# Rewriting the first and last dense stage of a four-layer graph network kernel

## What was changed

Both stages now take 512 rows (four tiles) at a step, 98 steps, with the steps written out instead of looped.

First stage: x plus the bias of block one is summed in PSUM by an identity matmul and a bf16 bias matmul (before: a GpSimd addition); likewise x, the product and both biases of block two (before: GpSimd and VectorE additions). The small layer-norm operations of the three blocks, each of another group, are done together. Records are made in 10 rounds of 10 tiles in two buffers (before: 25 rounds of 4).

Last stage: for a pair of tiles the order on TensorE is heads, heads, bias, bias, bias, bias, heads, heads. Six heads are relued as one ScalarE operation and chained on VectorE; for the other two ScalarE applies the gate as a scale, and VectorE adds them for four tiles at once.

```diff
 # dense_first, TensorE, step n (NG groups)
+    if n + 1 < NG:                                   # c = n + 1
+        pe.wait_ge(s.ld[c % XSLOTS], ...)
+        if c >= 2:
+            pe.wait_ge(s.s_h1, c - 1)
+        nc.tensor.matmul(F.xa[c % 2][0:q], K.ident[0:q, 0:q], F.x[c % XSLOTS][0:q], start=True, stop=False)
+        nc.tensor.matmul(F.xa[c % 2][0:q], K.onesb[0:3, 0:q], K.b3s[:, HEADS:HEADS + 1, :].to_broadcast((3, LT, D)),
+                         start=False, stop=True).then_inc(s.s_xa, 1)
+    if 0 <= n - 1 < NG:                              # c = n - 1
+        pe.wait_ge(s.s_h1, c + 1)
+        for t in range(LT):
+            last = nc.tensor.transpose(F.t1[:, t, 0:q], F.h1[0:q, t, :], K.ident[0:q, 0:q])
+        last.then_inc(s.s_t1, 1)
+    if 0 <= n - 4 < NG:                              # c = n - 4
+        pe.wait_ge(s.s_h3, c + 1)
+        for t in range(LT):
+            last = nc.tensor.transpose(F.t3[:, t, 0:q], F.row[c % RSLOTS][0:q, t, D:2 * D], K.ident[0:q, 0:q])
+        last.then_inc(s.s_t3, 1)
+    if 0 <= n - 1 < NG:                              # c = n - 1
+        nc.tensor.matmul(F.y[c % 2][0:q], K.ident[0:q, 0:q], F.x[c % XSLOTS][0:q], start=True, stop=False)
+        pe.wait_ge(s.s_c1, c + 1)
+        for t in range(LT):
+            nc.tensor.matmul(F.y[c % 2][0:q, t, :], F.ht1[:, t, 0:q], K.w1[:], start=False, stop=False)
+        nc.tensor.matmul(F.y[c % 2][0:q], K.onesb[0:3, 0:q], K.b3s[:, HEADS + 1:HEADS + 2, :].to_broadcast((3, LT, D)),
+                         start=False, stop=True).then_inc(s.s_y, 1)
+    if 0 <= n - 4 < NG:                              # c = n - 4
+        pe.wait_ge(s.s_c3, c + 1)
+        for t in range(LT):
+            last = nc.tensor.matmul(F.g[0:q, t, :], F.ht3[:, t, 0:q], K.wd[:], start=True, stop=True)
+        last.then_inc(s.s_g, 1)
 # ScalarE, step n: copies t1 (n - 1) and t3 (n - 4), then
+        act.wait_ge(s.s_stat, n + 1)
+        nc.scalar.activation(F.sd[0:q, k], F.var[0:q, k], ACT.Sqrt, bias=K.eps[0:q, :], scale=1.0 / D).then_inc(s.s_sd, 1)
+        act.wait_ge(s.s_sc, n + 1)
+        ...        # four relus each: h2 (n - 2, from F.y), h1 (n, from F.xa), h3 (n - 3, from row)
 # VectorE, step n
+        ...        # first_combine: mean and variance of 3 x 4 tiles from the halves of bn_stats, five operations
+        nc.vector.drain().then_inc(s.s_stat, 1)
+    if 0 <= n - 4 < NG:                              # c = n - 4
+        v.wait_ge(s.s_g, c + 1)
+        nc.vector.tensor_tensor(F.row[c % RSLOTS][0:q, :, 2 * D:ROW], F.g[0:q], ..., ALU.add)
+        nc.vector.drain().then_inc(s.s_row, 1)
+        ...        # record_degrees, record_links or record_rest in 3 of 9 steps
+        v.wait_ge(s.s_sd, n + 1)                     # first_vector
+        nc.vector.reciprocal(F.rstd[0:q, k], F.sd[0:q, k])
+        nc.vector.scalar_tensor_tensor(out=F.shift[0:q, k], ...)
+        nc.vector.drain().then_inc(s.s_sc, 1)
+        ...        # bn_stats of xa (n + 1) and of y (n - 1)
+        v.wait_ge(s.s_h2, c + 1)                     # c = n - 2
+        nc.vector.scalar_tensor_tensor(out=row[0:q, :, 0:D], in0=F.h2[0:q], scalar=0.25, in1=F.y[c % 2][0:q], ...)
+        ...        # bn_stats of row (n - 2)
 # GpSimd
-                    nc.gpsimd.tensor_tensor(xb[w][0:q], x[w][0:q], wide(b12, q), ALU.add).then_inc(s.s_xb, 1)
-                    nc.gpsimd.tensor_tensor(xa[w][0:q], x[w][0:q], wide(K.b2row, q), ALU.add).then_inc(s.s_xa, 1)
 # dense_last, TensorE
-                        for half in (0, 1):
-                            nc.tensor.matmul(ps_z[b][0:q, hs, :], at_[w][:, t, 0:q], K.w3[:, hs, :], start=True, stop=False)
-                            last = nc.tensor.matmul(ps_z[b][0:q, hs, :], K.onesb[0:3, 0:q], K.b3s[:, hs, :],
-                                                    start=False, stop=True)
+                heads(b0, c, t, q, LOWH, True)
+                heads(b0, c, t, q, HIGHH, True)
+                bias(b0, q, LOWH, False)
+                bias(b0, q, HIGHH, False).then_inc(s.s_z, 1)
+                free(j + 1)
+                bias(b1, q, LOWH, True)
+                bias(b1, q, HIGHH, True)
+                heads(b1, c, t + 1, q, LOWH, False)
+                heads(b1, c, t + 1, q, HIGHH, False).then_inc(s.s_z, 1)
 # ScalarE (CHAIN = 6, DIRECT = 2)
-                        nc.scalar.activation(z[w][0:q, t], ps_z[b][0:q], ACT.Relu).then_inc(s.zread[b], 1)
+                        nc.scalar.activation(zc[c % 2][0:q, t], ps_z[j % ZB][0:q, 0:CHAIN, :], ACT.Relu).then_inc(s.s_relu, 1)
+                        for k in range(DIRECT):
+                            nc.scalar.activation(zg[c % 2][0:q, k, t, :], ps_z[j % ZB][0:q, CHAIN + k, :], ACT.Relu,
+                                                 scale=gate[c % 3][0:q, t, CHAIN + k:CHAIN + k + 1]).then_inc(s.s_gated, 1)
 # VectorE
-                    for k in range(HEADS):
+                    for k in range(CHAIN):
                         ...
+                    for k in range(DIRECT):
+                        nc.vector.tensor_tensor(res[w][0:q], res[w][0:q], zg[c % 2][0:q, k], ALU.add)
```

More of the change, by code:

```diff
@@ L88, in constants @@
         part_i = s.sb("part_i", [D, 1], I32)
-        b3 = s.sb("b3", [1, HEADS * D])
-        b3p = [s.sb(f"b3p{n}", [1, HEADS * D], BF16) for n in range(3)]
-        NLOADS = 3 * 5 + 10
+        b3 = s.sb("b3", [1, (HEADS + 2) * D])
+        b3p = [s.sb(f"b3p{n}", [1, (HEADS + 2) * D], BF16) for n in range(3)]
+        NLOADS = 3 * 5 + 11
         @block.sync
@@ L390, in record_gathers @@
[L390 to L410, removed]
@@ L413, in record_indices @@
[L413 to L496, removed]
@@ L1619, in _ @@
             chunk_steps(v, K, 3, body)
[L1623 to L1646, removed]
@@ new lines, with node_groups, tile_rows, record_bufs @@
+LT = 4
+KR = 10
+XSLOTS, RSLOTS = 4, 5
+REC_FIRST, REC_EVERY = 5, 9
+def node_groups(K):
+    full, rest = divmod(K.N, LT * D)
+    assert rest % LT == 0
+    return [(c * LT * D, D) for c in range(full)] + ([(full * LT * D, rest // LT)] if rest else [])
+def tile_rows(dram, at, q):
+    return dram[at:at + q * LT, :].rearrange("(p t) d -> p t d", t=LT)
+REC_NAMES = ["rec_idx", "rec_arg", "rec_root", "rec_made"] + [f"rec_{n}{u}" for n in ("ea", "info", "sent") for u in (0, 1)]
+def record_bufs(s, K):
+    R = Box()
+    R.idx = s.sb("recidx", [P, 2, K.NT], I32)
+    R.inf = [s.sb(f"recinf{u}", [P, 2, KR, 4]) for u in range(2)]
+    R.rec = [s.sb(f"rec{u}", [P, KR, REC]) for u in range(2)]
+    R.recj = [s.sb(f"recj{u}", [P, KR, 4]) for u in range(2)]
+    R.pos = [s.sb(f"recpos{u}", [P, 2, KR], I32) for u in range(2)]
+    R.arg, R.root, R.inv = (s.sb("rec" + n, [P, 4, KR]) for n in ("arg", "root", "inv"))
+    R.x = [s.sb(f"recx{n}", [P, KR]) for n in range(4)]
+    return R
@@ new lines, in record_load, with record_gathers @@
+def record_load(sp, s, R, K, a, r):
+    if r >= 2:
+        sp.wait_ge(s.by_name[f"rec_sent{r % 2}"], (r // 2) * (16 * 2 * KR))
+    rows = a["edge_attr_32"][r * KR * P:(r + 1) * KR * P, :].rearrange("(t p) d -> p t d", p=P)
+    sp.dma_start(R.rec[r % 2][0:LOW, :, R_EA:R_EA + 32], rows[0:LOW]).then_inc(s.by_name[f"rec_ea{r % 2}"], 16)
+    sp.dma_start(R.rec[r % 2][LOW:P, :, R_EA:R_EA + 32], rows[LOW:P]).then_inc(s.by_name[f"rec_ea{r % 2}"], 16)
+def record_gathers(nc, gp, s, R, K, r):
+    gp.wait_ge(s.rec_idx, 2)
+    if r >= 2:
+        gp.wait_ge(s.rec_made, r - 1)
+    for n in range(2):
+        for t in range(KR):
+            nc.gpsimd.indirect_dma_start(R.inf[r % 2][:, n, t, :], None, K.info[:, :],
+                                         bass.IndirectOffsetOnAxis(ap=R.idx[:, n, r * KR + t:r * KR + t + 1], axis=0)
+                                         ).then_inc(s.by_name[f"rec_info{r % 2}"], 16)
@@ new lines, in record_words, with record_degrees @@
+def record_words(R, r):
+    f = R.inf[r % 2]
+    return [f[:, 0, :, w] for w in range(4)], [f[:, 1, :, w] for w in range(4)]
+def record_degrees(nc, v, s, R, K, r):
+    (outs, ins, ejs, eds), (outd, ind, ejd, edd) = record_words(R, r)
+    v.wait_ge(s.by_name[f"rec_info{r % 2}"], (r // 2 + 1) * (16 * 2 * KR))
+    TS = nc.vector.tensor_scalar
+    TS(R.arg[:, 0, :], outs, 1.0, None, ALU.add)
+    TS(R.arg[:, 1, :], outd, 1.0, None, ALU.add)
+    TS(R.arg[:, 2, :], ins, 1.0, None, ALU.add)
+    TS(R.arg[:, 3, :], ind, 1.0, None, ALU.add)
+    nc.vector.drain().then_inc(s.rec_arg, 1)
@@ new lines, in record_step, with first_bufs @@
+def record_step(n, part):
+    r, at = divmod(n - REC_FIRST, REC_EVERY)
+    return r if at == part and n >= REC_FIRST else None
+FIRST_NAMES = ["s_xa", "s_stat", "s_sd", "s_sc", "s_h1", "s_h2", "s_h3", "s_t1", "s_c1", "s_y", "s_x3", "s_t3", "s_c3",
+               "s_g", "s_row"]
+def first_bufs(s):
+    F = Box()
+    F.x = [s.sb(f"x{u}", [D, LT, D]) for u in range(XSLOTS)]
+    F.row = [s.sb(f"row{u}", [D, LT, ROW]) for u in range(RSLOTS)]
+    F.h1, F.h2 = s.sb("h1", [D, LT, D]), s.sb("h2", [D, LT, D])
```

(238 more changed lines are left out.)

398 lines of the change are left out of this document (205 added, 193 removed).

## The program it belongs to

```python
h = relu(layernorm(x)); x = x + gatv2_three_layers(h, edges)     # nodes without edges: x + b2
h = relu(layernorm(x)); x = x + gcn(h, edges)                    # without edges: x + h @ weight + bias
h = relu(layernorm(x)); x = x + lightgcn_three_hops(h, edges)    # without edges: x + h / 4
h = relu(layernorm(x))
coeff = softmax(h @ W_dict + b_dict)                             # 8 gates
for k in range(8):
    x += relu(aggregate(h @ W[k]) + b[k]) * coeff[:, k]
```

## The kernel as it stood

| What | Value |
|---|---|
| Time, median of 3 runs | 5776.49 us (5775.02 to 5787.75) |
| Profiled execution, its own time | 5791.19 us |
| Its span in the trace | 5789.6 us |
| VectorE busy | 3969.6 us (69%) |
| TensorE matmul busy | 3257.7 us (56%) |
| GpSimd busy | 2594.8 us (45%) |
| ScalarE busy | 2258.6 us (39%) |

### One profiled run, no edit

One profiled execution on the slowest core, in us unless ns is written; L12 is line 12 of the kernel. 1 busy time (PEld: TensorE's weight loads), 2 busy tenths in 40 slices (PEclk: granted clock), 3 DMA queues, 4 the chain that ended last, 5 costly groups with the idle time before them and its releaser, 6 DMA issues. The chain is left out here.

```text
span 5789.6 us, 64167 instructions
## 1 busy us (share of the span) xinstructions
PE 3257.7 (56%) x11069; PEld 1827.7 (32%) x11069; DVE 3969.6 (69%) x13588; ACT 2258.6 (39%) x4509; POOL 2594.8 (45%) x2150
## 2 busy tenths in 40 slices
PE   4764444444437647758221443332322299999998
PEld 1224443434414424424111442222222223333332
DVE  6988888888837676778545554434544378888888
ACT  2335555555537744425254121001323234444443
POOL 3546665666526625344231536777888700000000
PEclk9985555555557768879555555555555599999999
DMA  2002222222223312222464873334333222222221
GB/s 98 0 20 58 75 67 73 67 67 74 67 59 84 86 43 57 49 41 58 95 168 117 200 173 68 75 76 87 75 80 81 74 71 73 69 69 69 72 71 47
DMA packets 646979, 442.23 MB, mean 76 GB/s; under 512 B 279420, under 2 KB 588775, under 8 KB 646491
## 3 DMA queue, kind: packets, MB, share of 16 engines
q1 hardware_dynamic: 367097, 248.63, 15.1%
q0 software_dynamic: 134272, 121.82, 10.5%
q10 hardware_dynamic: 145475, 70.43, 4.6%
HBM read 233.73 MB, written 210.61 MB: 77 GB/s over the span
## 5 line engine op out<-in xcount | busy, mean ns | idle before, releaser
L1941 PE MATMUL last_ps_z<-k_w,last_at 128*128 128x512 f32 (+1 forms) x1580 | 881.6, 640 | 0.0
L1996 DVE SCALAR_TENSOR_TENSOR last_res<-last_z,last_gate,last_res 128x128 f32<-128x128 f32 x2765 | 775.1, 346 | 47.9 <-issue 5.6
L1964 ACT ACTIVATE last_z<-last_ps_z 128x1024 f32<-128x1024 f32 (+1 forms) x395 | 404.8, 1025 | 664.2 <-PE last_ps_z L1942 664.2
L1916 POOL DMA_DIRECT2D out<-last_res x79 | 42.7, 541 | 1109.1 <-DVEq L1999 1109.1
L743 POOL DMA_INDIRECT gat_g<-gat_out,gat_rec x200 | 252.6, 1263 | 405.5 <-DMA gat_rec<-records_d 322.6
L1848 PE MATMUL first_ps_t<-k_ident,first_row 128*128 128x128 f32 (+1 forms) x395 | 104.3, 429 | 490.7 <-ACTq L1805 490.7
L743 POOL DMA_INDIRECT gat_g<-in_x,gat_rec x200 | 259.8, 1299 | 230.7 <-issue 208.6
L1942 PE MATMUL last_ps_z<-k_b3s,k_onesb 3*128 3x512 bf16 (+1 forms) x790 | 304.2, 385 | 0.0
L1357 POOL DMA_INDIRECT hop_g<-hop,hop_rec x200 | 253.4, 1267 | 90.6 <-issue 58.5
L398 POOL DMA_INDIRECT first_recinf<-node_info,first_recidx x200 | 256.2, 1281 | 68.8 <-issue 68.5
L1941 PEld LDWEIGHTS last_ps_z<-k_w,last_at 128*128 128x128 f32 (+1 forms) x1580 | 233.8, 187 | 161.5 <-issue 161.5
(11 more groups left out here) (377 smaller groups left out, 9563.2 us busy)
## 6 DMA issues: line engine op xcount, KB each, us to landing
node_rows<-first_row SPq DMA_DIRECT2D x78, 660.0 KB
last_row<-node_rows SPq DMA_DIRECT2D x78, 660.0 KB
first_x<-in_x SPq DMA_DIRECT2D x78, 320.0 KB
out<-last_res POOLq DMA_DIRECT2D x78, 320.0 KB
gat_out<-gat_orow SPq DMA_DIRECT2D x75, 224.0 KB
hop<-hop_orow ACTq DMA_DIRECT2D x50, 224.0 KB
gat_rec<-records_d SPq DMA_DIRECT2D x75, 84.0 KB
rank_keyb_src<-in_src SPq DMA_DIRECT2D x1, 6250.0 KB, 18.0
```

The costliest lines, as they stand in the source:

```text
L1941: nc.tensor.matmul(ps_z[b][0:q, hs, :], at_[w][:, t, 0:q], K.w3[:, hs, :], start=True, stop=False)
L1964: nc.scalar.activation(z[w][0:q, t], ps_z[b][0:q], ACT.Relu).then_inc(s.zread[b], 1)
L1996: nc.vector.scalar_tensor_tensor(out=res[w][0:q, t, :], in0=z[w][0:q, t, k, :], scalar=gate[w][0:q, t, k:k + 1], in1=before, op0=ALU.mult, ...
```

## A guess before measuring

TensorE was taken to bound the last stage, a serial loop the new first stage; 5,776 us minus 120 (last stage) minus 20 (first stage) gives about 5,640 us, range 5,430 to 5,880.

## Timing with the edit

Faster: a run takes 1.1% less time than it did.

The change makes the kernel a little faster: 5,717.92 us (median of four runs, 5,714.08 to 5,720.75) against 5,778.86 us. The ratio is 0.9892, with a 95% interval of 0.9875 to 0.9909, so about 61 us are saved. The forecast was 5,640 us, a saving of 136 us.

What follows compares the result with a forecast made beforehand.

Steps and rivals of the forecast that it cites:

- the price of the first stage: First dense stage: 101 steps of 11.2 us plus some 95 us record work, 1,220 us against 1,240, saving 20.
- The last stage: Last dense stage: grouping saves TensorE about 0.4 us per tile, VectorE nearly sets the pace; some 120 us saved.
- The serial loop of the first stage: New first-stage loop: TensorE waits for ScalarE's h1 pass, next scales for gate logits; relus and hand-over add 4.4 us.
- The clock of the first stage: New first stage: TensorE's clock near 0.8, as in a stretch with 69% busy; step about 11.2 us.
- The old first stage: First stage of the kernel before: 83 steps of 14.9 us, or 1,240 us.
- The strongest way to slower: First stage: the clock stays at 0.50 throughout, the step takes 15.2 us, the kernel ends near 6,040 us.
- one more way to gain: First stage: the end of VectorE's 6.3 us stalls at one small operation, 139 us of 1,000, might give about 5,500.

## Review

### Why the prediction missed the size, with most of its mechanisms right

The main cause of the measured outcome: the last stage became 120 us shorter because TensorE and VectorE were relieved together, and the first stage became 55 us longer because its new loop is a serial ring through TensorE, ScalarE and VectorE, with TensorE falling back to half its clock in every step. With one wait of that ring moved (VectorE adds the gate logits at the end of its step instead of ahead of the scales), the kernel took 5,258 us instead of 5,718, and the first stage 794 us instead of 1,253.

The step of the prediction that failed is the price of the first stage: it was forecast to become 20 us shorter, 1,220 us against 1,240, and became 55 us longer, 1,253 against 1,198. In that sum the clock of the new stage and the length of the old one were mis-sized.

- **The last stage: right, 120 us forecast, 120 us measured, the exact hit in part luck.** The prediction said that the grouped order saves TensorE about 0.4 us per tile and that VectorE then sets the pace near 2.5 us. No row of the kernel before shows the 0.4 us. With the old order put back the kernel took 1.0064 of the time before, and the traces give 0.45 us per tile for alternating heads and biases. VectorE set the pace at 2.59 us. From 2.84 us that is 0.25 us per tile, about 98 us on 390 tiles; the rest of the 120 us, which the prediction did not price, lies in a shorter start and end of the stage and in three tiles less (392 instead of 395). Neither half works alone: the grouping without VectorE's relief saved 0.5% (5,763 against 5,789 us), the rest of the new stage without the grouping still took 2.83 us per tile and 1,135 of 1,154 us, and together, with the first stage left as it was, they saved 2.2% (5,661 against 5,785 us).
- **The serial loop of the first stage: right.** The prediction added up one step as TensorE's whole part plus 4.4 us for two ScalarE passes and the hand-over. The timeline shows that chain, with 4.1 us for the hand-over and the passes. That the wait for the gates closes it, and not the amount of work on TensorE, is shown by moving that wait: with the same matmuls the stage fell to 794 us.
- **The clock of the first stage: here the sum failed.** The prediction put a step at about 11.2 us "at a clock near 0.8", and took this clock from a stretch of another stage, with other matmuls and other waits. The rows at hand showed 0.50 in the old first stage and 0.80 there, and the sum used the upper end; 0.70 was measured. TensorE's part at full clock was right: 5.4 us forecast, 5.5 us measured where extra matmuls in TensorE's wait held the clock at 0.95, and with these the kernel took 5,530 us. At 0.70 the same sum gives 4.4 + 7.7 = 12.1 us, and in the timeline the steps with little or no record work do take 11.4 to 12.7 us, 12.0 on average. With its 101 steps and 95 us of record work the forecast would then have been about 1,317 us, 64 too many: all 98 steps average 12.7 us (79 in 1,000 us), so the record work costs some 65 us, an estimate, and three steps were charged that do not exist. This second error hid two thirds of the first.
- **The old first stage: overrated by 42 us.** The prediction charged 83 steps of 14.9 us, 1,240 us, four of them for filling and emptying the pipeline; the stage took 1,198, which is its 79 steps at 15.2 us (three steps take 45.5 us in the timeline). The new stage was put at 1,220 us and took 1,253, 33 more. Together the two turn 20 us of gain into 55 of loss: 75 us, and the whole gain fell short by as much (61 instead of 136).
- **The strongest way to slower** (the clock stays at 0.50, the kernel ends near 6,040 us) did not come: the clock rises within each step. In the timeline of the kernel after, TensorE begins a step at 0.50 and ends it at 1.00; the first identity matmul takes 2.04 us, and the gate matmuls at the end 1.06, as with the clock held at 0.95.

Of loops like this ring the Trainium skill says in "TensorE: Matmul & The Clock Gate", section "HAM oscillation — how this bites in real kernels": a loop that alternates bursts of matmuls with waits starts each burst cold and pays for it every time. The trace agrees: 2.04 us for the first matmul of a step behind a 4.2 us wait, 1.10 us where the wait was filled.

The prediction named one more way to gain: in the kernel before, one small VectorE operation took 6.6 us in every third step of the first stage, 139 us in 1,000. The trace before shows what ran beside it, four GpSimd additions of x and a bias:

```profile
1043.05 6.60 DVE L638 SCALAR_TENSOR_TENSOR first_ln12shift<-first_ln12mv,first_ln12rstd 128x5 f32<-128x5 f32 x1
1043.62 1.55 POOL L1714 TENSOR_TENSOR first_xb<-first_x,first_b 128x640 f32<-128x640 f32 x1
1045.12 1.53 POOL L1722 TENSOR_TENSOR first_xa<-first_x,k_b2row 128x640 f32<-128x640 f32 x1
1046.61 1.53 POOL L1714 TENSOR_TENSOR first_xb<-first_x,first_b 128x640 f32<-128x640 f32 x1
1048.10 1.52 POOL L1722 TENSOR_TENSOR first_xa<-first_x,k_b2row 128x640 f32<-128x640 f32 x1
```

All 24 of these long operations end 0.02 to 0.04 us after the last of four such additions. The change takes the additions off GpSimd, and the operation in the same place takes 0.17 us. The stalls did end, but the ring set the pace, and the stage did not become shorter. Left open: no run moved the additions alone.
